# A four-layer attention and expert network on one core: a filled last key tile, inverse square roots on GpSimd, and gelus two experts at a time

## The edit

The last key tile is computed with all 128 rows: the 124 columns behind the 4 last keys are filled with copies of other keys, by one more DMA for each head and phase, and their values and the ones that count them are zero. The variance and its power of -0.5 are computed on GpSimd, in place of a variance on VectorE, a square root on ScalarE and a reciprocal on VectorE, and the common list gives them fewer slots. In layer 2 both gelus of a pair of experts follow each other, in place, in one of three hidden buffers; each down product is interleaved with the up products of the expert two further on, piece by piece. The list counts 0.7 us for each copy of an up product to VectorE.

```diff
+PAD = KT * P - KEYS
...
+def hidden(k):
+
+    return k % 3
...
-    out += [(1, Step("POOL", "square", (u, tag))), (7, Step("DVE", "sumsq", (u, tag))), (1, Step("DVE", "var", (u, tag))),
-            (1, Step("ACT", "root", (u, tag))), (5, Step("DVE", "rstd", (u, tag))), (1, Step("POOL", "scale", (u, tag)))]
+    out += [(1, Step("POOL", "square", (u, tag))), (7, Step("DVE", "sumsq", (u, tag))), (1, Step("POOL", "var", (u, tag))),
+            (0, Step("POOL", "rstd", (u, tag))), (0, Step("POOL", "scale", (u, tag)))]
...
+    if not f["gated"]:
+        out.append((0, Step("SP", "cwget", (u, lp, 1))))
     for k in range(E):
-        if k + 1 < E:
-            out.append((0, Step("SP", "cwget", (u, lp, k + 1))))
+        if f["gated"]:
+            if k + 1 < E:
+                out.append((0, Step("SP", "cwget", (u, lp, k + 1))))
+            for j in range(n):
+                gated(k, j)
+            if k:
+                for c in range(n):
+                    down(k - 1, c)
+            continue
         for j in range(n):
-            if f["gated"]:
-                gated(k, j)
-            else:
-                out.append((1, Step("PE", "up", (u, lp, k, j))))
-                out.append((3 if by_dve(u, lp) else 0, Step("DVE" if by_dve(u, lp) else "ACT", "upc", (u, lp, k, j))))
-        if k:
-            for c in range(n):
-                down(k - 1, c)
-        if not f["gated"]:
-            out.append((0, Step("ACT", "gelu", (u, lp, k))))
-            for j in range(2):
-                out.append((0, Step("POOL", "hscale", (u, lp, k, j))))
+            out.append((1, Step("PE", "up", (u, lp, k, j))))
+            out.append((3, Step("DVE", "upc", (u, lp, k, j))) if by_dve(u, lp) else (0, Step("ACT", "upc", (u, lp, k, j))))
+            if k > 1:
+                down(k - 2, j)
+        if k % 2:
+            out += [(0, Step("ACT", "gelu", (u, lp, i))) for i in (k - 1, k)]
+            for i in (k - 1, k):
+                out += [(0, Step("POOL", "hscale", (u, lp, i, j))) for j in range(2)]
+                if i + 2 < E:
+                    out.append((0, Step("SP", "cwget", (u, lp, i + 2))))
     out.append((8, None))
-    for c in range(n):
-        down(E - 1, c)
+    for k in range(E - 1 if f["gated"] else E - 2, E):
+        for c in range(n):
+            down(k, c)
...
-            routec=1.6, routed=0.4, gatea=0.7, gateb=0.7, ysum=0.7)
+            routec=1.6, routed=0.4, gatea=0.7, gateb=0.7, ysum=0.7, upc=0.7)
...
+        minus_half = sb("minus_half", [P, QT])
+        K = [sb("KA", [P, KEYS + PAD], F16), sb("KB", [P, KEYS + PAD], F16)]
...
-        tb = sb("tb", [P, 2, QB])
+        tx = sb("tx", [P, 4, QB])
...
+        tb, xk = tx[:, 0:2, :], tx[:, 2:4, :]
+        hid = [hT[:], ag[:].rearrange("p a b c -> p (a b) c"), tx[:]]
...
-                        last = pe.matmul(pair[0:n, j, :], K[p % 2][rows(h), kt * P:kt * P + n], QP[p % 3][rows(h), :], start=True, stop=True)
+                        last = pe.matmul(pair[:, j, :], K[p % 2][rows(h), kt * P:kt * P + P], QP[p % 3][rows(h), :], start=True, stop=True)
...
-                        last = pe.matmul(AV[ROWS * h:ROWS * h + VC, :], V[l % 2][0:n, kt, g * HG + h, :],
-                                         prob[0:n, (e + h // 2) % RING, (h % 2) * QB:(h % 2) * QB + QB], start=kt == 0, stop=kt == KT - 1)
+                        last = pe.matmul(AV[ROWS * h:ROWS * h + VC, :], V[l % 2][:, kt, g * HG + h, :],
+                                         prob[:, (e + h // 2) % RING, (h % 2) * QB:(h % 2) * QB + QB], start=kt == 0, stop=kt == KT - 1)
...
-                    pair = pair_of(o, p, kt, half)[0:n]
-                    act.activation(prob[0:n, e % RING, :], pair.rearrange("p a b -> p (a b)"),
+                    pair = pair_of(o, p, kt, half)
+                    act.activation(prob[:, e % RING, :], pair.rearrange("p a b -> p (a b)"),
...
-                elif s.what == "root":
-                    wait_ge(*o.sem("var", *s.key))
-                    act.activation(stat[:, 2, :], stat[:, 1, :], ACT.Sqrt).then_inc(sem["bgA"], 1)
...
-                    wait_ge(*o.sem("gelu", u, lp, k - 1))
-                    act.activation(ag[:, j // 2, j % 2, :], bank_of(o, "up", u, lp, k, j), ACT.Copy).then_inc(sem["bgA"], 1)
+                    wait_ge(*o.sem("down", u, lp, k - 3, 3))
+                    act.activation(hid[hidden(k)][:, j, :], bank_of(o, "up", u, lp, k, j), ACT.Copy).then_inc(sem["bgA"], 1)
                 elif s.what == "gelu":
                     u, lp, k = s.key
+                    h = hid[hidden(k)]
                     wait_ge(*o.sem("upc", u, lp, k, 3))
-                    wait_ge(*o.sem("down", u, lp, k - 1, 3))
-                    act.activation(hT[:], ag[:].rearrange("p a b c -> p (a b) c"), ACT.Gelu).then_inc(sem["bgA"], 1)
+                    act.activation(h, h, ACT.Gelu).then_inc(sem["bgA"], 1)
...
+                elif s.what == "var":
+                    eps = 1e-6 if s.key[1][0] == "r" else 1e-5
+                    wait_ge(*o.sem("sumsq", *s.key))
+                    pool.tensor_scalar(stat[:, 1, :], stat[:, 0, :], 1.0 / D, eps, ALU.mult, ALU.add).then_inc(sem["bgG"], 1)
+                elif s.what == "rstd":
+                    wait_ge(*o.sem("var", *s.key))
+                    pool.tensor_tensor(stat[:, 3, :], stat[:, 1, :], minus_half[:], ALU.pow).then_inc(sem["bgG"], 1)
...
+                        if end == KT:
+                            sp.dma_start(K[p % 2][ROWS * h:ROWS * h + STACK, KEYS:], kst[l % 2, g, h, :, KEYS - PAD:]).then_inc(
+                                sem[f"d_k{4 * (p % 2) + i}"], 16)
...
+        def clear_values(i, n):
+
+            pool.memset(V[i][:, 0:KT - 1, :, DH:VC], 1.0)
+            pool.memset(V[i][:, KT - 1, :, :], 0.0).then_inc(sem["row"], 1)
+            pool.wait_ge(sem["row"], n)
+            pool.memset(V[i][0:keys_of(KT - 1), KT - 1, :, DH:VC], 1.0)
```

More of the change, by code:

```diff
@@ L164, in more @@
     def more(s):
+        if s.what == "kload":
+            return 4 * (s.key[1] == len(K_PIECES) - 1)
         return {("wffn", 1): 1, ("wffn", 2): 1, ("wffn", 3): 3}.get((s.what, s.key[0]), 0) - (s.what == "wffn")
@@ L498, in build @@
         stat = sb("stat", [P, 4, QT])
-        K = [sb("KA", [P, KEYS], F16), sb("KB", [P, KEYS], F16)]
+        minus_half = sb("minus_half", [P, QT])
+        K = [sb("KA", [P, KEYS + PAD], F16), sb("KB", [P, KEYS + PAD], F16)]
         V = [sb("VA", [P, KT, HEADS, VC]), sb("VB", [P, KT, HEADS, VC])]
@@ L539, in build @@
         hT = sb("hT", [P, H_RING, QB])
-        tb = sb("tb", [P, 2, QB])
+        tx = sb("tx", [P, 4, QB])
         ag = sb("ag", [P, 2, 2, QB])
-        xk = sb("xk", [P, 2, QB])
         cwb = sb("cwb", [P, 2, QB])
@@ L560, in build @@
         q32 = ag[:].rearrange("p a b c -> p (a b) c")
-        q16 = tb[:].rearrange("p a c -> p (a c)").bitcast(F16).rearrange("p (g c) -> p g c", g=NG)
+        q16 = tb.rearrange("p a c -> p (a c)").bitcast(F16).rearrange("p (g c) -> p g c", g=NG)
         folds = prob[:].rearrange("p r c -> p (r c)").bitcast(F16).rearrange("p (u j c) -> p u j c", u=2, j=FOLD)
@@ L646, in tensor @@
                     l, b, g = phase(p)
-                    n = keys_of(kt)
                     pair = pair_free(p, kt, half)
@@ L765, in tensor @@
                         wait_ge(*o.sem("hscale", u, lp, k, c // 2))
+                        h = hid[hidden(k)][:, c, :]
                     else:
                         wait_ge(*o.sem("gatec" if l == 3 else "gateb", u, lp, k, c))
-                    pe.matmul(bank, Fout[0:fs, w, c, :], hT[0:fs, (nk * k + c) % H_RING, :], start=first, stop=c == nk - 1).then_inc(sem["bgP"], 1)
+                        h = hT[0:fs, (nk * k + c) % H_RING, :]
+                    pe.matmul(bank, Fout[0:fs, w, c, :], h, start=first, stop=c == nk - 1).then_inc(sem["bgP"], 1)
                 elif s.what == "yT":
@@ L964, in vector @@
                             wait_ge(*o.sem("yadd", u, last_pass(u)))
+                    elif u == -1:
+                        wait_ge(*o.sem("var", -2, "a"))
                     dve.tensor_reduce(stat[:, 0, :], xs[:, tiles(b), :], AX.X, ALU.add).then_inc(sem["bgV"], 1)
@@ L973, in vector @@
                     dve.tensor_reduce(stat[:, 0, :], sq[:], AX.X, ALU.add).then_inc(sem["bgV"], 1)
[L974 to L980, removed]
                 elif s.what == "routea":
@@ L1072, in vector @@
                     wait_ge(*o.sem("up", u, lp, k, j))
-                    wait_ge(*o.sem("gelu", u, lp, k - 1))
-                    dve.tensor_copy(ag[:, j // 2, j % 2, :], bank_of(o, "up", u, lp, k, j)).then_inc(sem["bgV"], 1)
+                    wait_ge(*o.sem("down", u, lp, k - 3, 3))
+                    dve.tensor_copy(hid[hidden(k)][:, j, :], bank_of(o, "up", u, lp, k, j)).then_inc(sem["bgV"], 1)
                 elif s.what == "ysum":
@@ L1189, in gpsimd @@
                     u, lp, k, j = s.key
-                    h = hT[:, 2 * j:2 * j + 2, :]
```

(10 more changed lines are left out.)

## The computation

```python
scores = jax.nn.sigmoid(jnp.einsum('blhd,bshd->bhls', q, k))      # layer 2
o = jnp.einsum('bhls,bshd->blhd', scores, v).reshape(B, L, E)
...
for e in range(E):                                                # layer 2, after its router
    h = jax.nn.gelu(x_flat @ expert_up[e].T, approximate=False)   # 512 wide
    out_e = h @ expert_down[e].T
    output = output + comb[:, e:e + 1] * out_e
...
var = jnp.mean(x * x, axis=-1, keepdims=True)                     # layer 1, twice
return x * jax.lax.rsqrt(var + RMS_EPS) * w
...
x = x + _L2_xattn_ref(_layernorm(x, axis=-1), ctx_1024, ctx_1024, ...)
x = x + _L2_ffn_ref(_layernorm(x, axis=-1), ...)
```

## Baseline

| | before |
|---|---|
| median of 3 runs | 4997.12 us (4990.17 to 5007.92) |
| profiled execution: time, span | 5031.64 us, 5029.7 us |
| TensorE matmul busy | 4397.9 us, 87% of the span |
| ScalarE busy | 3745.2 us, 74% |
| VectorE busy | 3230.1 us, 64% |
| GpSimd busy | 780.8 us, 16% |
| mean granted TensorE clock | 0.912 of full speed |

### One profiled run, no edit

One profiled execution on the slowest core, in us unless ns is written; L12 is line 12 of the kernel. 1 busy time (PEld: TensorE's weight loads), 2 busy tenths in 40 slices (PEclk: granted clock), 3 DMA queues, 4 the chain that ended last, 5 costly groups with the idle time before them and its releaser, 6 DMA issues. The chain is left out here.

```text
span 5029.7 us, 67681 instructions
## 1 busy us (share of the span) xinstructions
PE 4397.9 (87%) x26750; PEld 1000.1 (20%) x26750; DVE 3230.1 (64%) x5637; ACT 3745.2 (74%) x4108; POOL 780.8 (16%) x651
## 2 busy tenths in 40 slices
PE   3689888999888988899998999898888888889887
PEld 2212111121112221112222222111111111122112
DVE  1588989788878888878830211011297679887943
ACT  2667777776767776777789888977977777777785
POOL 2001000240003410034431011011001110025002
PEclk7579999898989998989999999998998899999998
DMA  2311000100001110010101121010001100010001
GB/s 68 83 32 48 11 8 16 33 21 8 11 16 48 31 39 11 13 37 23 42 18 39 52 63 37 21 41 19 11 11 32 27 12 11 10 29 28 10 1 45
DMA packets 93240, 140.04 MB, mean 28 GB/s; under 512 B 16536, under 2 KB 54432, under 8 KB 92912
## 3 DMA queue, kind: packets, MB, share of 16 engines
q1 hardware_dynamic: 92912, 135.61, 9.6%
HBM read 115.19 MB, written 20.36 MB: 27 GB/s over the span
## 5 line engine op out<-in xcount | busy, mean ns | idle before, releaser
L812 ACT ACTIVATE prob<-scores 128x1024 f32<-128x1024 f32 (+1 forms) x3264 | 3199.7, 1023 | 931.6 <-PE scores L659 919.8
L918 DVE TENSOR_REDUCE mpart<-side 128x1 f32<-128x512 f32 (+1 forms) x4784 | 2895.2, 663 | 619.4 <-PE side L679 597.4
L670 PE MATMUL av<-prob,VB 128*9 128x512 f32 x6528 | 915.1, 634 | 0.5 <-ACT prob L812 0.5
L670 PE MATMUL av<-prob,VA 128*9 128x512 f32 x6528 | 914.4, 634 | 1.0 <-ACT prob L812 0.8
L679 PE MATMUL side<-KB,QP 32*128 32x512 f16 (+1 forms) x2496 | 729.8, 403 | 132.8 <-DVE mpart L918 116.4
L679 PE MATMUL side<-KA,QP 32*128 32x512 f16 (+1 forms) x2288 | 656.6, 395 | 115.7 <-DVE mpart L918 100.0
L659 PE MATMUL scores<-QP,KA 32*128 32x512 f16 (+1 forms) x3264 | 662.7, 408 | 71.1 <-ACT prob L812 62.0
L659 PE MATMUL scores<-QP,KB 32*128 32x512 f16 (+1 forms) x3264 | 639.9, 400 | 85.1 <-ACT prob L812 74.6
L679 PEld LDWEIGHTS side<-KB,QP 32*128 32x128 f16 x2496 | 175.9, 92 | 994.7 <-DVE mpart L918 840.8
L679 PEld LDWEIGHTS side<-KA,QP 32*128 32x128 f16 x2288 | 160.8, 91 | 892.7 <-DVE mpart L918 747.1
L752 PE MATMUL side<-xnT,Fin 128*128 128x512 f32 (+1 forms) x448 | 262.4, 678 | 27.5 <-DVE mpart L918 20.8
(11 more groups left out here) (160 smaller groups left out, 2354.7 us busy)
## 6 DMA issues: line engine op xcount, KB each, us to landing
cwb<-weights SPq DMA_DIRECT2D x80, 256.0 KB, 3.7
KA<-kstacks SPq DMA_DIRECT2D x192, 96.0 KB
KB<-kstacks SPq DMA_DIRECT2D x192, 96.0 KB
Fin<-in_Fin SPq DMA_DIRECT2D x64, 256.0 KB, 2.8
ctxc<-in_ctxT SPq DMA_DIRECT2D x48, 256.0 KB, 3.0
kstacks<-hi SPq DMA_DIRECT2D x96, 128.0 KB, 2.4
hT<-in_mask SPq DMA_DIRECT2D x16, 400.2 KB, 3.3
kstacks<-lo SPq DMA_DIRECT2D x48, 128.0 KB, 2.6
```

The lines of the kernel that those rows point to most:

```text
L670: last = pe.matmul(AV[ROWS * h:ROWS * h + VC, :], V[l % 2][0:n, kt, g * HG + h, :], prob[0:n, (e + h // 2) % RING, (h % 2) * QB:(h % 2) * ...
L812: act.activation(prob[0:n, e % RING, :], pair.rearrange("p a b -> p (a b)"), ACT.Exp if softmax(l) else ACT.Sigmoid, scale=SCALE).then_inc ...
L918: dve.tensor_reduce(mpart[:, qt, h, c:c + 1], bank_of(o, "max", p, i)[:, 0:chunk_of(c)], AX.X, ALU.max).then_inc(sem["red"], 1)
```

## On the chip

Faster: a run takes 1.5% less time than it did.

| | before | after |
|---|---|---|
| median | 5000.09 us (4990.17 to 5007.92, 4 runs) | 4927.24 us (4907.56 to 4936.75, 4 runs) |
| ratio, 95% interval | | 0.985 (0.9815 to 0.9886) |
| span of the profiled execution | 5029.7 us | 4934.6 us |
| mean granted TensorE clock | 0.912 | 0.946 |
| table loads on ScalarE | 78 | 25 |

The account below looks back on a forecast made before the run. It took ScalarE, with TensorE right behind, to pace attention. Savings of 40 us (sigmoid layer), 33 (softmax layers) and 5 (opening and tail), less 1 (filled tile) and 3 (side bank), made 74 us: 4922 us, range 4875 to 4962.

Parts of the forecast that it names:

- the filled tile as nearly free: Last key tile of attention: filling it costs 1 us in all, since exponentials on 4 partitions take 1004 ns against 1023.
- the half clock behind stops of ScalarE: In attention, before a gelu the granted clock was 1.00, after the stop 0.50: some 1.4 us of lost work per stop.
- each root in the sigmoid layer: Square root of a norm in sigmoid attention: removing its stop saves 2.57 + 1.4 us; 6 norms and 4 gelu stops, 40 us.
- each stop 2.2 us: Root or gelu stop of ScalarE in softmax layers, where VectorE's maxima share the limit: 15 x 2.2 = 33 us saved.
- The count of table loads: ScalarE inside attention: 17 x 2 + 16 = 50 loads removed, 1.283 us each, 64 us of ScalarE.
- 8 gelu stops fewer: Layer 2's experts in attention: gelus in pairs halve their 32 loads, and 8 of the 25 vanishing stops are gelus.
- a side bank held longer: Unit 5's experts beside maxima: down products spread over more slots hold one of three side banks longer, 3 us back.
- a held bank that starves the maxima: Through unit 5's experts: one condition, with slow GpSimd power and costly back-to-back gelus, for ending slower, about 5015 us; slower 0.02.

## Afterwards

### Why the total was nearly right and its main term wrong

Each ratio here is the time of a kernel against the kernel before on the same chip.

**The main cause.** The last key tile of each phase has 4 keys. In the kernel before, its value products use 4 rows of TensorE, and about 3 us behind their start the granted clock fell to 0.5 (1.2 GHz), although TensorE was busy 3.32 of the 4 us up to the fall; with all 128 rows it was busy the same 3.32 us in the same place and the clock stayed at 1.00. The clock fell at 16 of the 22 phase ends that are followed by a search for maxima, and stayed down for 3 to 41 us; with the value products alone run over 128 rows it fell at 2. Filling the tile alone, with all 78 table loads left in, gave a ratio of 0.9865 (0.9824 to 0.9907), about 67 us where the whole change saves 73; running only the value products over all 128 rows gave 0.9858. A phase with nothing but maxima beside it fell from 142.9 to 132.2 us, at clock 1.00 in place of 0.88. In the sigmoid layer, without maxima beside it, the filled tile gave only 8 us (1043.8 to 1035.7).

**The step that failed: the filled tile as nearly free.** The prediction priced it by the exponentials, 1004 ns on 4 partitions against 1023 on 128, and took 1 us off. That row is right and answers another question. The loss lay in what followed the 4-row products, a key tile's value products at 1.90 us in place of 1.05. It had looked at the half clock behind stops of ScalarE only; a look at the clock behind each phase's last tile would have shown falls where nothing had stopped. The Trainium skill, in "TensorE: Matmul & The Clock Gate", section "What's actually happening", says that the gate follows how busy the PE has been recently. By matmul busy time alone this case does not agree: that was 3.32 of 4 us with the fall and without it, and the rows of the value products, changed by themselves, took the falls away.

**The norms: right in the sigmoid layer, too much beside maxima.** The prediction gave each root in the sigmoid layer two loads and 1.4 us of lost clock, 24 us for six. With the norms alone the sigmoid stretch (phases 15 to 22, without maxima) went from 1043.8 to 1017.6 us, and on top of the filled tile from 1035.7 to 1009.4: 26 us both times. In softmax phases it gave each stop 2.2 us, 24 us for eleven roots. On top of the filled tile, phases 23 to 31 gained 7 us (1307.4 to 1300.8) and phases 1 to 14 show no gain: 2083.1 us, against 2068.4 with the filled tile and 2083.0 with only its value rows filled. In all, the norms brought 25 us by the spans of the traces (4937.2 to 4912.6), and 53 were put. The count of table loads was right: 50 went inside attention, and 53 in all, from 78 to 25, each 1.283 us. The Trainium skill, in "ScalarE activation tables: per-element evaluation and per-set limits", section "What a function is on this engine", has 1283 ns for a switch of set, and the trace agrees.

**The pairs: a loss, where the sum had a gain.** The sum counted 8 gelu stops fewer, 4 at 4 us in the sigmoid layer and 4 at 2.2 beside maxima, 25 us, and 3 us back for a side bank held longer. With the change's other two parts in place, the pairs saved 5 us in the sigmoid stretch (1009.4 to 1004.6), where 16 were put, and cost 25 behind it (1300.8 to 1326.3). The cause is the interleaving of down and up products: with the down products back in a block and the gelus still paired, phase 25, with experts of layer 2 beside maxima, went from 205.0 to 181.0 us and the kernel to a median of 4896.17 us (ratio 0.9764). On the same chip the kernel without pairs had 4916.84 us (0.9809). So gelus in pairs were themselves a gain, 21 us by these medians and 10 by the spans of the traces. The mis-sized term is the 3 us for spreading the down products: the interleaving cost some 31 us by the medians (4927.24 against 4896.17, on two chips) where 3 were put. The direction of that warning (a held bank that starves the maxima) was right. That the bank is what holds the maxima up is argued from their waits and not shown by itself: TensorE idled 12.5 us ahead of the products for the maxima against 4.6, and the clock was lower as well, 0.88 against 0.94 in that phase.

**Why 4922 came out near 4927 all the same.** That was luck: the mis-sized terms cancelled. The filled tile gave about 67 us where -1 was put, the norms about 25 where 53 were put, and the pairs lost 10 us by medians or 22 by spans where 22 of gain were put. The forecast total was borne out, its account was not.

### What to carry to other kernels

Read the granted clock beside busy time at every seam of a loop. A short last tile can cost far more in the tiles that follow than it saves, so run it at full row count with zero operands where that does not change the result. Price a removed stop by the stretch that it stands in, and test the price there: six roots with their twelve table loads (15 us) were worth 26 us in the sigmoid layer, and eight loads of gelus (10 us) only 5. Where products share a ring of banks, measure the interleaving of a product that accumulates with others against the same product in one run; here the run was faster. And when single parts add up to far more than the whole, look for one loss that they all touch.

### What the runs showed of the hardware

- The clock can fall while TensorE is kept busy (3.32 of the last 4 us, with no pause over 0.3 us). Behind eight matmul instructions of 4 rows and 512 columns (1.04 us together) it fell to 0.5; with 128 rows in the same place, for the same 1.04 us, it stayed at 1.00.
- How long such a fall lasts differs between executions with the same order of products: phase 6, with nothing but maxima beside its attention, began with 34 us at half clock in one (142.9 us) and with none in another (132.2 us). At half clock TensorE was busy 32.48 of 34.1 us, twice for 7.7 us without a pause.
- The spread of times fits that: 13 runs of the kernel before took 4996.92 to 5036.91 us, and on the same chip 4 with full value rows took 4946.78 to 4948.55 us and 4 with the whole tile filled 4939.53 to 4956.91 us.
- A power of 128 x 4 elements takes GpSimd 1.02 us:

```profile
L1156 POOL TENSOR_TENSOR stat<-stat,minus_half 128x4 f32<-128x4 f32 x20 | 20.4, 1020 | 1.7
```
